# Feed-forward part as one stream of slices of 128 middle columns, down products three slices behind, weights split by quarters

### What does this kernel compute?

```python
T = B * S                                          # 2048 tokens, D = 256, hidden 1024, E = 8, K = 2
cap = max(1, int(T * CAP_FACTOR / E))              # 320 rows for each expert and choice
probs_full = softmax(xt @ gate_w)
top_p, top_i = lax.top_k(probs_full, K)
for k in range(K):
    ...                                            # buf: each expert's tokens, out of reach beyond cap
    h = gelu(jnp.einsum('ecd,edf->ecf', buf, w1) + b1[:, None, :])
    y = jnp.einsum('ecf,efd->ecd', h, w2) + b2[:, None, :]
    y = y + jnp.einsum('ecr,erd->ecd', gelu(jnp.einsum('ecd,edr->ecr', buf, wd)), wu)
    out = out + tok * keep * w                     # tok: the token's row of y, w: its probability
sh = gelu(xt @ sw1 + sb1) @ sw2 + sb2
sh = sh + gelu(xt @ swd) @ swu
out = out + 0.2 * sh
```

### What was edited?

The 4 shared blocks and the 8 expert blocks become one list of 12 blocks of 9 units: unit 0 is the low-rank slice, units 1 to 8 the slices of 128 middle columns. TensorE runs the up products of unit n and then the down products of unit n - 3, across the borders of blocks; each block's down products add up in 4 or 5 accumulators that are kept open, and the last two units of a block are multiplied together. The engines' programs are written out for all 108 units in place of loops. The last group's mixing steps are put at fixed units (`LATE`). Weights are loaded in halves into two buffers (`w_stage`, `w2_stage`) and split in quarters; the first set's w1, its low-rank weights and the first x2 are loaded and split in the attention of the last group. Rows, weights and targets of the experts get two buffers, and sending an expert's rows moves to unit 3 of the next block.

```diff
+QUARTERS = 4
+QUARTER = CC * HID // QUARTERS
+UNITS = FC + 1
+LAG = 3
+RING = LAG + 2
...
+        BLOCKS = [("shared", g) for g in range(NG)] + [("expert", e) for e in range(E)]
+        NB = len(BLOCKS)
+        LAST_UNIT = NB * UNITS - 1
+        FIRST = BLOCKS.index(("expert", 0))
+        SHARED_OF = [i for i in range(NB) if BLOCKS[i][0] == "shared"]
+        SETS = [sum(BLOCKS[i][0] == "expert" or BLOCKS[i - 1][0] == "expert" for i in range(1, at + 1)) for at in range(NB)]
...
+        def columns(at):
+            return [slice(0, CAP), slice(CAP, SLOTS)] if is_expert(at) else [slice(0, GT)]
...
+        LATE = dict(ms=2, sum1=2, stats1=4, x1=4, key0=6, key1=6, top=6, diff=7, keep_arg=8, exp_args=9, keep_arg_d=10,
+                    exp_args_d=10, new_terms=11, num=12, den=13, den_kept=14, num_kept=15, num_new=16, quot1=17, quot2=18,
+                    quot3=19, mix0=21, mix1=21, x2=22, x2T0=24, x2T1=24, logits=25, choice=26, places=27)
...
+            def load_w1(w, h):
+                if w:
+                    sp.wait_ge(s["w1_split"], QUARTERS * (w - 1) + 2 * h + 2)
+                sp.dma_start(half_of(w_stage, h), half_of(w1[w], h)).then_inc(s[f"w1_ld{h}"], 16)
...
+            for e in range(E):
+                w = SETS[BLOCKS.index(("expert", e))] + 1
+                if w < NSETS:
+                    load_wd(w)
+                    load_wu(w)
+                    load_w1(w, 0)
+                if e + 1 < E:
                     load_rows(e + 1)
+                if w < NSETS:
+                    load_b1(w)
+                    load_w2(w, 0)
+                    load_w1(w, 1)
+                    load_w2(w, 1)
...
+                    if ahead and r == 0:
+                        if 1 <= hp <= QUARTERS:
+                            rest_w1(0, hp - 1)
+                        if hp == QUARTERS + 1:
+                            rest_wd(0)
...
+            def hidden_rest(n):
+                k = USE[n]
+                rest(k + 1, "gelu_done", [h[:, 0:GT] for h in hid[n % RING]], full[k % 4][:], "hid_rest")
...
+            def send(e):
+                if e == 0:
+                    wait_apart(pool, s["combined"], FILLED, waits)
+                wait_apart(pool, s["meta_done"], e + 1, waits)
                 for j in range(ST):
+                    wait_apart(pool, s["down_evac"], TILES[BLOCKS.index(("expert", e))] + j + 1, waits)
                     pool.indirect_dma_start(
+                        expert_out, bass.IndirectOffsetOnAxis(targets[e % 2][:, j:j + 1], 0), rows_out[e % 2][j], None,
                         bounds_check=K * NTOK - 1, oob_is_err=False).then_inc(s["combined"], 16)
...
+            for n in range(NB * UNITS):
+                at, u = divmod(n, UNITS)
+                if u and not is_expert(at):
+                    hidden_rest(n)
+                if n % 2 and n < 2 * QUARTERS:
+                    rest_w2(0, n // 2)
+                if UNITS <= n < UNITS + NP:
+                    fill_out(n - UNITS)
+                rests_of_weights(at, u)
+                if u == 3 and at and is_expert(at - 1):
+                    send(BLOCKS[at - 1][1])
+                for step in late_steps(n):
+                    mixing(NG - 1, step, late=True)
+                sent = n - LATE["places"] - 1
...
+                elif 0 <= sent < GB:
+                    if sent == 0:
+                        wait_apart(pool, s["rows_done"], ONE + NG, waits)
+                    for k in range(K):
+                        scatter(sent, k)
...
-            def down(j, base, rests=None):
-                pe.wait_ge(s["down_evac"], ONE + base + max(j - 1, 0))
-                to = y_ps[:, 2 * (j % 2), :]
-                t = slice(j * P, (j + 1) * P)
-                for f in range(FC):
-                    for i, k in ((0, 0), (0, 1), (1, 0)):
-                        nc.tensor.matmul(to, hid[i][:, f, t], w2_p[k][:, f * C:(f + 1) * C], start=(f == i == k == 0), stop=False)
-                if rests is not None:
-                    pe.wait_ge(s["low_rest"], rests)
-                nc.tensor.matmul(to, low_sb[:, t], wu_sb[:], start=False, stop=True).then_inc(s["down_done"], 1)
-            def shared_down(g):
-                pe.wait_ge(s["gelu_done"], ONE + (FC + 1) * (g + 1) - 1)
-                pe.wait_ge(s["hid_rest"], FC * (g + 1))
-                for j in range(GB):
-                    down(j, GB * g, g + 1 if j == 0 else None)
...
+            def up(n):
+                at, u = divmod(n, UNITS)
+                if u == 0:
+                    pe.wait_ge(s["wd_split"], SETS[at] + 1)
+                    if is_expert(at):
+                        pe.wait_ge(s["slots_split"], TURNS * (BLOCKS[at][1] + 1))
+                    else:
+                        pe.wait_ge(s["x2_split"], SHARED_OF.index(at) + 1)
+                elif u % 2:
+                    pe.wait_ge(s["w1_split"], QUARTERS * SETS[at] + u // 2 + 1)
+                for h, cols in enumerate(columns(at)):
+                    unit = USE[n] + h
+                    to = banks[unit % len(banks)][:, 0:cols.stop - cols.start]
+                    if unit >= len(banks):
+                        pe.wait_ge(s["gelu_done"], unit - len(banks) + 1)
+                    for j, (c, i, k) in enumerate(products):
+                        lhs = w1_of(c, i, u - 1) if u else wd_p[i][:, c, :]
+                        m = nc.tensor.matmul(to, lhs, feed[at % 2][k][:, c, cols], start=(j == 0), stop=(j == len(products) - 1))
+                    m.then_inc(s["up_done"], 1)
+            def hid_products(n, j):
+                f = n % UNITS - 1
+                for i, k in ((0, 0), (0, 1), (1, 0)):
+                    m = nc.tensor.matmul(accs[j], hid[n % RING][i][:, j * P:(j + 1) * P], w2_p[k][:, f * C:(f + 1) * C], start=False,
+                                         stop=(f == FC - 1 and i == 1), skip_group_check=True)
+                return m
+            def down(n):
+                at, u = divmod(n, UNITS)
+                ready = [USE[n] + h for h in range(len(columns(at)))]
+                if u == 0:
+                    if at == 0:
+                        pe.wait_ge(s["y_evac"], ONE + NG)
+                    else:
+                        pe.wait_ge(s["down_evac"], TILES[at])
+                    pe.wait_ge(s["wu_done"], SETS[at] + 1)
+                    rested(pe, ready[-1])
+                    for j in range(ntiles(at)):
+                        m = nc.tensor.matmul(accs[j], low_sb[:, j * P:(j + 1) * P], wu_sb[:], start=(j % 2 == 0), stop=False,
+                                             skip_group_check=True)
+                    m.then_inc(s["down_step"], 1)
+                    return
+                if u % 2:
+                    pe.wait_ge(s["w2_split"], QUARTERS * SETS[at] + u // 2 + 1)
+                if u == UNITS - 2:
+                    return
+                rested(pe, ready[-1])
+                for j in range(ntiles(at)):
+                    if u == UNITS - 1:
+                        hid_products(n - 1, j)
+                    m = hid_products(n, j)
+                    if u == UNITS - 1 and (j % 2 or j == ntiles(at) - 1):
+                        m.then_inc(s["down_done"], 1)
+                if u < UNITS - 1:
+                    m.then_inc(s["down_step"], 1)
...
+            pe.wait_ge(s["proj0_free"], ONE + 3 * NP * NG)
+            up(0)
+            pe.wait_ge(s["proj1_free"], ONE + 3 * NP * NG)
+            up(1)
+            up(2)
             outs(NG * NP - 1, 1, True)
+            for step in late_steps(2):
+                mixing(NG - 1, step, late=True)
             pe.wait_ge(s["gated_done"], ONE + 2 * NP * NG)
+            downs = 0
+            for n in range(LAG, NB * UNITS + LAG):
+                at, u = divmod(n, UNITS)
+                if n == FIRST * UNITS:
+                    pe.wait_ge(s["rows_done"], ONE + NG)
+                    turn_slots(0, 0)
+                    turn_slots(0, 1)
+                    down(downs)
+                    turn_slots(0, 2)
+                    down(downs + 1)
+                    down(downs + 2)
+                    downs += LAG
+                if n < NB * UNITS:
+                    up(n)
+                if downs == n - LAG:
+                    down(downs)
+                    downs += 1
+                if is_expert(at + 1) and at + 1 > FIRST and u in (2, 4, 6):
+                    turn_slots(BLOCKS[at + 1][1], u // 2 - 1)
+                for step in late_steps(n):
+                    mixing(NG - 1, step, late=True)
...
+            def gelu(n):
+                at, u = divmod(n, UNITS)
+                for h, cols in enumerate(columns(at)):
+                    k = USE[n] + h
+                    size = cols.stop - cols.start
+                    bank, whole = banks[k % len(banks)][:, 0:size], full[k % 4][:, 0:size]
+                    act.wait_ge(s["up_done"], k + 1)
+                    if k >= 4:
+                        rested(act, k - 4)
```

(182 more changed lines are left out.)

614 lines of the change are left out of this document (253 added, 361 removed).

### What did one profiled run look like?

One profiled execution on the slowest core, in us unless ns is written; L12 is line 12 of the kernel. 1 busy time (PEld: TensorE's weight loads), 2 busy tenths in 40 slices (PEclk: granted clock), 3 DMA queues, 4 the chain that ended last, 5 costly groups with the idle time before them and its releaser, 6 DMA issues.

```text
span 1076.7 us, 19313 instructions
## 1 busy us (share of the span) xinstructions
PE 968.8 (90%) x6524; PEld 894.2 (83%) x6528; DVE 674.8 (63%) x1147; ACT 461.7 (43%) x853; POOL 508.7 (47%) x383
## 2 busy tenths in 40 slices
PE   6899999999999999999999869689899999999960
PEld 5799998888998888989889858578799999999960
DVE  4755556788657788556896567742455755466526
ACT  3545443343333432333423264155355644566413
POOL 6766653453324654135643357544543355343515
PEclk9999999999999999999999978899899999999995
DMA  7565766665454553464635425000332332323115
GB/s 249 202 231 207 252 221 202 227 205 168 124 182 156 157 177 117 142 206 128 187 122 163 151 106 196 1 1 14 136 99 82 116 116 85 123 71 131 60 49 202
DMA packets 85211, 155.21 MB, mean 144 GB/s; under 512 B 8831, under 2 KB 38819, under 8 KB 82851
## 3 DMA queue, kind: packets, MB, share of 16 engines
q1 hardware_dynamic: 79138, 136.48, 39.1%
q0 software_dynamic: 6016, 17.98, 4.8%
HBM read 111.81 MB, written 43.66 MB: 144 GB/s over the span
## 4 chain that ended last, share of the span: by engine, by line
PE 67%; DVE 15%; issue 8%; ACT 5%; DMA 4%; POOL 1%; SPq 0%; DVEq 0%; ACTq 0%; POOLq 0%
PE proj_ps L705 19%; PE y_ps L904 15%; PE val_ps L717 8%; PE y_ps L752 7%; PE mixed_ps L739 5%; PE score_ps L729 4%; PE proj_ps L889 4%; DMA rows_in<-slot_rows 2%; PE turn_ps L766 2%; DVE hid_p L1592 2%; ACT hid_p L1124 1%; DVE gated L1243 1%; PE score_ps L889 1%; PE mixed_ps L889 1%; DVE den L1314 1%
## 5 line engine op out<-in xcount | busy, mean ns | idle before, releaser
L705 PE MATMUL proj_ps<-x_all,w_both 128*128 128x512 f32 x1152 | 294.9, 400 | 10.6 <-DVE x_all L1428 7.9
L705 PEld LDWEIGHTS proj_ps<-x_all,w_both 128*128 128x128 f32 x1152 | 208.4, 190 | 48.8 <-DVE x_all L1428 7.9
L583 POOL TENSOR_TENSOR sq_sum<-sq_sum,square 128x512 f32<-128x512 f32 x64 | 82.7, 1292 | 263.5 <-ACT square L1004 263.2
L904 PE MATMUL y_ps<-w_p,hid_p 128*128 128x256 f32 x1344 | 174.5, 289 | 11.4 <-issue 8.6
L904 PEld LDWEIGHTS y_ps<-w_p,hid_p 128*128 128x128 f32 x1344 | 170.1, 197 | 12.4 <-issue 10.0
L621 POOL TENSOR_TENSOR w_p<-stage,w_p 128x2048 fp32r<-128x2048 f32 x16 | 74.1, 4631 | 115.9 <-ACT w_p L1138 108.8
L998 ACT ACTIVATE tanh_qk<-proj_ps 128x512 f32<-128x512 f32 x128 | 76.0, 597 | 106.5 <-PE proj_ps L705 106.5
L1592 DVE TENSOR_TENSOR hid_p<-full,hid_p 128x320 fp32r<-128x320 f32 x128 | 98.5, 802 | 21.1 <-ACT hid_p L1124 21.1
L752 PE MATMUL y_ps<-wo_both,gated 128*128 128x256 f32 (+1 forms) x768 | 106.6, 288 | 4.8 <-POOL gated L586 4.8
L1124 ACT ACTIVATE full<-proj_ps,b_sb 128x320 f32<-128x320 f32 (+1 forms) x80 | 47.9, 599 | 138.5 <-PE proj_ps L889 114.1
L889 PE MATMUL proj_ps<-feed,w_p 128*128 128x320 f32 (+1 forms) x480 | 89.6, 337 | 19.4 <-ACT hid_p L1124 11.8
(11 more groups left out here) (207 smaller groups left out, 1554.3 us busy)
## 6 DMA issues: line engine op xcount, KB each, us to landing
w_both<-w_parts SPq DMA_DIRECT2D x72, 512.0 KB, 4.5
stage<-in_w SPq DMA_DIRECT2D x16, 1024.0 KB, 5.0
w_parts<-w_both SPq DMA_DIRECT2D x24, 512.0 KB, 4.5
w_both<-w_parts SPq DMA_DIRECT2D x48, 256.0 KB, 3.2
wo_both<-wo_parts SPq DMA_DIRECT2D x24, 512.0 KB, 5.4
w_stage<-in_wp SPq DMA_DIRECT2D x24, 256.0 KB, 4.5
slot_rows<-init_row POOLq DMA_DIRECT2D x8, 650.0 KB, 4.8
rows_in<-slot_rows SPq DMA_DIRECT2D x8, 650.0 KB, 4.1
```

The costliest lines, as they stand in the source:

```text
L583: g_.tensor_tensor(out=sq_sum[:], in0=sq_sum[:], in1=square[r][:], op=ALU.add).then_inc(s["sq_added"], 1)
L705: m = nc.tensor.matmul(proj_ps[bank][:], w_slot[i][:, a:a + HD], x_all[k][:, c, g * GT:(g + 1) * GT], start=(n == 0), stop=(n == len(produ ...
L904: nc.tensor.matmul(to, hid[i][:, f, t], w2_p[k][:, f * C:(f + 1) * C], start=(f == i == k == 0), stop=False)
```

### What were the times without the change?

| | |
|---|---|
| time before, median of 3 (lowest to highest) | 1081.69 us (1078.17 to 1081.82) |
| the profiled execution: its own time, its span | 1078.46 us, 1076.7 us |
| PE busy (matmul), share of the span | 968.8 us, 90% |
| PEld, DVE, ACT, POOL busy | 894.2, 674.8, 461.7, 508.7 us |
| chain that ended last, by engine | PE 67%, DVE 15%, issue 8%, ACT 5%, DMA 4% |
| HBM traffic over the span | 155 MB, 144 GB/s |

### What happened to the run time?

Run time went down by 2.5%.

| | before | with the change |
|---|---|---|
| time, median (lowest to highest) | 1079.93 us (1077.98 to 1081.82, 4 runs) | 1052.25 us (1050.58 to 1055.86, 4 runs) |
| ratio, 95% interval | | 0.9748 (0.9713 to 0.9784) |
| the profiled execution: its own time, its span | 1078.46, 1076.7 us | 1055.86, 1054.1 us |
| PE busy | 968.8 us | 964.7 us |

27.7 us went. The profiled execution of the changed kernel is the slowest of its four, 3.6 us above the median, so its stages give 22.6 us. They are cut at three products of TensorE: the first one of the fourth group's attention, the last one on the heads' values (`mixed_ps`), and the end of the last down product.

What follows compares the result with a forecast made beforehand. TensorE was taken to bound the feed-forward part, its work unchanged, so only idle time could be won: 55 - 16 - 3 - 4 = 32 us, giving 1050 us, range 1032 to 1070.

Steps and rivals of the forecast that it cites:

- 55 us to be had: Feed-forward part: TensorE idle 33.1 us (620 to 770 us) and 13.4 us (experts), plus about 9 us for five slow starts.
- 16 us of waits that stay: Feed-forward part: waits left for the last group's mixing chain on VectorE and for GpSimd's rests, weight splits and row scatters.
- 3 us in the last attention group: Last attention group: the splits moved into it may cost 3 us.
- 4 us at the end: After the last product: five sends of about 1 us each, not one, because the last expert's accumulators end nearly together; 4 us.
- The rival: Expert units: handing over idles TensorE 0.65 us in each of 72, 47 us lost, about 1097 us; chance of slower 0.08.
- the one on the experts: Experts, 770 to 1040 us: TensorE idle 13.4 us; up products between another unit's down products fill waits for gelu and rests.

### Why was the prediction right, and what it left unnamed?

The forecast was 1050 us within 1032 to 1070; measured were 1052.25 us. The gain was forecast at 32 us and came to 27.7; that the times lie only 2 us apart is in part luck, since the forecast counted from 1082 us and the kernel before was then measured at 1079.93 us. The sum of the forecast was: 55 us to be had from TensorE's idle time and slow starts in the feed-forward part, less 16 us of waits that stay, 3 us in the last attention group and 4 us at the end. By the traces:

- What can be had, less what stays: 55 - 16 = 39 us forecast, 34.4 us measured (429.0 to 394.6 us). The 16 us were set aside for the last group's mixing and for GpSimd. These waits came to 7.4 us: 5.3 us for the last group's layer norm and 2.1 us for smaller ones. Two others, for which the forecast had nothing, came to 15.2 us, so TensorE still waits 22.6 us in that part: 5.1 us for the emptying of the accumulators on VectorE, and 10.1 us for the experts' rows. That the two errors nearly meet is luck. Expert 1's rows are asked for only when expert 0's weights and targets have been read from the one row buffer, a unit after expert 0 began, and TensorE needs them a unit later: 7.4 us.
- 3 us in the last attention group: 2.7 us (129.8 to 132.5). Of these 1.5 us went when the first w1 and its low-rank weights were split after the attention.
- 4 us at the end: 3.0 us (34.6 to 37.6), five sends 1.28 us apart from the last products on in place of one.
- The rival, 0.65 us of idle time in each of 72 expert units: none; TensorE was busy for 240.00 of 240 us from 770 us on.

The step that was right in size but left its cause unnamed is the one on the experts. The forecast put their idle time down to gelu and rests, which down products between up products would cover. It did not say why the rests were late, and that is the main cause of the loss there. Before, GpSimd computed the rest of an expert's w2 in one instruction of 4.66 us at the moment when VectorE had to compute the first rests of the hidden values. VectorE's subtraction, 0.49 us at the median, then took up to 5.64 us; ScalarE ran out of buffers, and TensorE out of banks. With three quarters of that one instruction left out, in the kernel before and with nothing else changed, an expert took 31.90 us in place of 34.24 us, the feed-forward part 412.3 us in place of 429.0, and the kernel 1062.08 us in place of 1081.94. That is the expert time of the change, reached without any of its new order: 16.7 of the 34.4 us. With the same instruction cut in four, one straight after the other, nothing was gained (1085.38 us, some 34.5 us an expert). So it counts where GpSimd's work lies. In the kernel before, GpSimd's rest of w1 was as long (4.6 us in each expert), but it lay beside down products, and TensorE did not wait there. The change spreads the quarters over the block, one to three in a row. With the blocks back in order and the rest of the change kept, six quarters in a row behind the last up products held two rests of VectorE for 7.67 us, and TensorE did not wait there either.

Whether the alternation would have cured the experts by itself, with w2's rest left whole, is not shown: no run has the new order with the old instruction. That it can cover a hold is seen. With the change one rest beside three quarters in a row (3.80 us) still took 4.08 us, and TensorE stood still for none of it.

```profile
903.83 3.80 POOL L678 TENSOR_TENSOR w_p<-w_stage,w_p 128x512 fp32r<-128x512 f32 x3
903.91 4.08 DVE L1650 TENSOR_TENSOR hid<-full,hid 128x320 fp32r<-128x320 f32 x1 [0.54 <-ACT hid L1283]
```

The Trainium skill, "SBUF — State Buffer", section "SBUF: two separate sides", says that VectorE with two SBUF inputs and GpSimd reading SBUF take turns on a shared pair of ports, each for a whole instruction. The trace agrees that VectorE stands still beside GpSimd's reads, up to 5.64 us beside instructions of 4.56 to 4.66 us; in the run with four in a row it stood for up to 6.03 us, where the four took 5.05 to 5.76 us together.

The other 17.7 us of the 34.4 lie in the shared blocks and the head of the first expert. There two waits of the kernel before are gone: 6.17 us for the split of the first weights, and 8.56 us in the second shared block. The row of the second names nothing that TensorE waited for, but GpSimd's eight rests beside it ran until 685.23 us, and TensorE went on at 685.34. With the change GpSimd's rests took up to 2.36 us there, and TensorE waited 1.1 us for them in all. Three runs price parts of this. With the first weights split after the attention the kernel took 1057.22 us, 5 us more. With a lag of one unit in place of three it took 1070.79 us in one run, with 21.1 us of waits for these rests. With the blocks put back in order and the rest of the change kept it took 1068.18 us, 15.9 us more; TensorE waited 16.8 us for the rests, but 12.6 of that were two waits behind a gelu that ScalarE began late, since the last group's mixing stood before it. An estimate from the rows speaks for the order: up products take 1.36 us a unit and GpSimd's rest 1.3 to 2 us, so in one run of up products GpSimd falls behind. That the lag counts there is seen in one run; what the alternation alone is worth stays open.

Open as well is the 6.1 us by which the first three groups' attention ended later in the profiled execution. That stage varied by 4.6 us between executions of the same code, and no run was made for it.

### What carries over to other kernels?

When an engine's instruction has a median of 0.5 us and a longest of 5.6 us, look at what GpSimd does at that moment before its order is blamed; then ask who waited for the long one. Shorten the suspect alone, even by leaving work out, for that prices the cause at once (19.9 us here, from 1081.94 to 1062.08 us). And when transfers share one in-order queue, a new order of the work needs a new order of the requests: with the blocks put back in order and the requests left behind the weights, TensorE waited 43.6 us for the experts' rows. Before a run that puts an old order back is used as a price, look at what each of its waits hangs on: here the longest two hung on steps that the run had moved.

### What did the runs show of the hardware?

- VectorE's subtraction of two SBUF operands (128x320) takes 0.49 us at the median, and up to 5.64 us beside a GpSimd subtraction of 128x2048 (4.56 to 4.66 us).
- It did not get in between GpSimd subtractions that followed one another: beside four of 128x512 (5.05 to 5.76 us in all) one took up to 6.03 us, and beside six (7.55 us) two took 7.67 us together.
- GpSimd is slowed as well: its rests of 128x512 take 1.25 us at best and 2.06 us each beside VectorE's long work on the mix (16.49 us for eight, in the kernel before).
